# Fourier attention: weighted sums of two tiles in two column groups of one PSUM bank, joined by VectorE

## What was changed

The even tile of a unit goes to partitions 0 to 16 of `av_ps`, the odd one to partitions 32 to 48, so a chunk is summed in two parts. Both are now weighed after place 3, one straight behind the other; only in a unit whose two tiles belong to different chunks (3 units of 27) does the second stay after place 7. At the end of a chunk ScalarE copies the first part to `sums`, and VectorE adds the second part to it from PSUM: after the multiply of place 3 where the chunk ended with a unit's second tile, after the multiply of place 6 where it ended with the first. `read_out`, for which the store and TensorE's first tile of the next chunk wait, is now counted up by VectorE's add.

```diff
-WEIGH_PLACES = (3, 7)
+PAIR_PLACES = (3, 3)
+EDGE_PLACES = (3, 7)
+LANES = 32
...
+        half_out = sem("f_half_out")
...
                         if tile == 0 and not (type(j) is int and j == 0 and w == 0):
                             pe.wait_ge(read_out, 2 * NQ * j + (UT * w + k) // KT)
-                        nc.tensor.matmul(av_ps[0:VW, 0:QC], vv[:, par, tile, :], pow4[:, w % RING, k, :],
-                                         start=(tile == 0), stop=(tile == KT - 1)).then_inc(weighed, 1)
+                        nc.tensor.matmul(av_ps[LANES * k:LANES * k + VW, 0:QC], vv[:, par, tile, :], pow4[:, w % RING, k, :],
+                                         start=(tile < 2), stop=(tile >= KT - 2)).then_inc(weighed, 1)
...
-                                if place in WEIGH_PLACES and not (first and w < 2):
-                                    weigh(j, w - 2, WEIGH_PLACES.index(place))
+                                for k in range(UT):
+                                    edge = UT * (w - 2) % KT == KT - 1
+                                    if place == (EDGE_PLACES if edge else PAIR_PLACES)[k] and not (first and w < 2):
+                                        weigh(j, w - 2, k)
...
-                        nc.scalar.activation(sums[:, ring, :], av_ps[0:VW, 0:QC], ACT.Copy).then_inc(read_out, 1)
+                        nc.scalar.activation(sums[:, ring, :], av_ps[0:VW, 0:QC], ACT.Copy).then_inc(half_out, 1)
...
+                    def add_sums(j, w, k):
+
+                        g = UT * w + k + 1
+                        if g % KT:
+                            return
+                        group = g // KT - 1
+                        ring = group % 2
+                        dve.wait_ge(half_out, 2 * NQ * j + group + 1)
+                        nc.vector.tensor_tensor(sums[:, ring, :], av_ps[LANES:LANES + VW, 0:QC], sums[:, ring, :], ALU.add).then_inc(read_out, 1)
...
                                 nc.vector.scalar_tensor_tensor(prod[:, w % RING], slots[:, place % 3, :, 0:QC], GNORM,
                                                                prod[:, w % RING], ALU.mult, ALU.mult).then_inc(chained, 1)
+                                if c == 2 and not (first and w < 3):
+                                    add_sums(j, w - 3, 1)
+                                if c == 4 and not (first and w < 2):
+                                    add_sums(j, w - 2, 0)
...
+                    add_sums(BH // 2, -1, 1)
```

More of the change, by code:

```diff
@@ L963, in _, with step @@
                         split_rest(0, tile)
-                    def step(j):
+                    def add_sums(j, w, k):
[6 more added lines that the diff above has]
+                        nc.vector.tensor_tensor(sums[:, ring, :], av_ps[LANES:LANES + VW, 0:QC], sums[:, ring, :], ALU.add).then_inc(read_out, 1)
+                    def step(j, first):
                         for w in range(STEP):
@@ L980, in step @@
                                     split_rest(j + 1, w // EVERY)
-                    step(0)
+                    step(0, True)
                     with dve.Fori(1, BH // 2) as j:
-                        step(j)
+                        step(j, False)
+                    add_sums(BH // 2, -1, 1)
             @block.gpsimd
```

## The program it belongs to

```python
diff = q[:, :, :, None, :] - k[:, :, None, :, :]
s = jnp.where(near0, R, jnp.sin(R * safe) / safe)     # safe: diff, or 1 where it is near 0
score = jnp.prod(s, axis=-1)                          # over the 16 dims of a head
a4 = score ** 4
attn = a4 / (jnp.sum(a4, axis=-1, keepdims=True) + EPS)
out = jnp.einsum('bhqk,bhkd->bhqd', attn, v)
```

## Baseline

| | before |
|---|---|
| time, median of 3 (lowest to highest) | 8269.01 us (8263.76 to 8271.77) |
| the profiled execution | 8269.14 us, span 8267.3 us |
| PE busy | 6191.8 us, 75% |
| DVE busy | 6088.4 us, 74% |
| ACT busy | 4350.6 us, 53% |
| POOL busy | 4366.8 us, 53% |

### One profiled run, no edit

The page is one execution under the profiler, slowest core; times in us unless marked ns, Lnnn a source line. Parts: engine busy times, 40 slices in busy tenths (PEclk is TensorE's granted clock), DMA queues, the critical chain, the costliest instruction groups (busy, mean ns, idle before and its releaser), DMA issues. The chain is left out here.

```text
span 8267.3 us, 108173 instructions
## 1 busy us (share of the span) xinstructions
PE 6191.8 (75%) x25869; PEld 2449.2 (30%) x25869; DVE 6088.4 (74%) x6423; ACT 4350.6 (53%) x5646; POOL 4366.8 (53%) x2208
## 2 busy tenths in 40 slices
PE   1111078888888888888888888888888888887778
PEld 1110023333333333333333333333333333332455
DVE  4333078888888888888888888888888888887444
ACT  3333056666666656665556566655666665665111
POOL 1112156666666666666666666666666666665000
PEclk6555589999999999999999999999999999999666
DMA  6668544444444444444444444444444444444010
GB/s 153 171 172 200 183 150 144 143 143 143 143 142 141 142 141 141 141 143 143 142 143 143 143 143 142 143 143 142 144 142 144 142 143 143 146 142 145 24 26 20
DMA packets 303734, 1141.52 MB, mean 138 GB/s; under 512 B 36909, under 2 KB 67860, under 8 KB 288468
## 3 DMA queue, kind: packets, MB, share of 16 engines
q1 hardware_dynamic: 302932, 1132.57, 47.2%
HBM read 796.23 MB, written 343.39 MB: 138 GB/s over the span
## 5 line engine op out<-in xcount | busy, mean ns | idle before, releaser
L974 DVE SCALAR_TENSOR_TENSOR f_prod<-f_slots,f_prod 128x768 f32<-128x768 f32 x5184 | 4918.2, 956 | 1105.6 <-PE f_slots L779 707.0
L779 PE MATMUL f_slots<-f_wq,f_wk 108*128 108x384 f16 x13828 | 3172.5, 334 | 765.5 <-DVE f_prod L974 598.7
L1005 POOL TENSOR_TENSOR f_expo<-f_expo,f_last 128x768 f32<-128x768 f32 x865 | 1574.0, 1820 | 2313.8 <-ACT f_last L876 2313.8
L779 PEld LDWEIGHTS f_slots<-f_wq,f_wk 108*128 108x128 f16 x13828 | 1068.1, 98 | 3252.5 <-DVE f_prod L974 1595.3
L1011 POOL TENSOR_TENSOR f_prod<-f_prod,f_expo 128x768 f32<-128x768 f32 x864 | 1568.6, 1815 | 68.4 <-DVE f_prod L974 68.4
L791 PE MATMUL f_av_ps<-f_pow,f_vv 128*17 128x384 f32 x3456 | 1441.6, 499 | 4.1 <-ACT f_pow L887 4.1
L872 ACT ACTIVATE f_prod<-f_slots 128x768 f32<-128x768 f32 x865 | 701.7, 811 | 1371.2 <-PE f_slots L779 1371.2
L868 ACT ACTIVATE f_expo<-f_slots 128x768 f32<-128x768 f32 x865 | 701.8, 811 | 1189.6 <-PE f_slots L776 1189.5
L776 PE MATMUL f_slots<-f_ex 98*128 98x384 f16 x5190 | 1050.5, 341 | 180.2 <-DMA f_wk<-s_feat 99.0
L883 ACT ACTIVATE f_pow<-f_prod,f_r 128x768 f32<-128x768 f32 x864 | 801.3, 927 | 45.4 <-POOL f_prod L1011 45.4
L994 POOL TENSOR_TENSOR f_uu<-f_uu,f_vb 128x1152 f32<-128x1152 f32 x297 | 781.9, 2633 | 71.9 <-DMA f_vb<-s_ktrig 50.3
(11 more groups left out here) (130 smaller groups left out, 2930.6 us busy)
## 6 DMA issues: line engine op xcount, KB each, us to landing
f_wq<-s_feat SPq DMA_DIRECT2D x195, 648.0 KB
f_wk<-s_feat SPq DMA_DIRECT2D x195, 648.0 KB
s_feat<-f_part SPq DMA_DIRECT2D x396, 288.0 KB, 2.7
f_uu<-s_qtrig SPq DMA_DIRECT2D x301, 216.0 KB
f_vb<-s_qtrig SPq DMA_DIRECT2D x301, 216.0 KB
f_uu<-s_ktrig SPq DMA_DIRECT2D x297, 216.0 KB
f_vb<-s_ktrig SPq DMA_DIRECT2D x297, 216.0 KB
f_odd<-s_qpows SPq DMA_DIRECT2D x66, 576.0 KB
```

Of the source, the lines that this page charges most:

```text
L779: mm = nc.tensor.matmul(slots[:, slot, k, 0:QC], wk[:, par, what, kt], wq[:, par, what, q], start=True, stop=True)
L974: nc.vector.scalar_tensor_tensor(prod[:, w % RING], slots[:, place % 3, :, 0:QC], GNORM, prod[:, w % RING], ALU.mult, ALU.mult).then_inc(c ...
L1005: nc.gpsimd.tensor_tensor(expo[:, w % RING], expo[:, w % RING], last[:], ALU.mult).then_inc(joined, 1)
```

## Measured

The edit cost 4.9% of the run time.

| | before | after |
|---|---|---|
| time, median of 4 (lowest to highest) | 8266.39 us (8248.85 to 8271.77) | 8670.66 us (8666.8 to 8672.47) |
| ratio, 95% interval | | 1.0492 (1.0474 to 1.051) |
| mean granted clock of TensorE over the span | 0.888 | 0.849 |

What follows compares the result with a forecast made beforehand. VectorE's multiplies were held to nearly set the pace. Freed TensorE time -150 us, adds +96 us, and gate waits +50 and +115 us summed to +110 us: about 8380 us, range 8200 to 8560.

Steps and rivals of the forecast that it cites:

- the step on TensorE's freed time: TensorE's shorter sums cut VectorE's waits for filled slots: some 0.35 us, useful in half of 864 units, -150 us.
- What bounds the kernel: Where the change acts, VectorE's multiplies nearly set the pace; its waits for filled slots are 707 us, 0.82 us a unit.
- The overlap: TensorE's two tiles in two column groups: second instruction beside the next tile's first at best, a quarter saved, some 0.35 us.
- The place: Moving a unit's second tile on TensorE from place 7 to 3 costs nothing of its own.
- Adds and gate: At chunk ends: 192 VectorE adds of 0.5 us, +96 us; waits from TensorE standing behind them, +50 and +115 us.
- The strongest way out that it named: Column groups overlap fully, freeing 0.7 us a unit where VectorE waits: 400 us back against 260, near 8130 us; faster 0.21.

## Looking back

### Why the prediction had the direction and not the size

The forecast was slower, 8380 us, with a range of 8200 to 8560; the time is 8670.66 us, outside it. It summed up to +110 us against the kernel before, and the change cost +404. Of the 294 us between them, the step on TensorE's freed time accounts for about four fifths. A unit is two tiles, and while VectorE works on it TensorE fills nine places, 0 to 8, and does the sums between them; 27 units are a round, and there are 32 rounds. "Half clock" below is the time in a round in which TensorE's granted clock was at the lower of its two levels; a plain unit is one without float32 exponent matmuls on TensorE and without a `split_rest` on VectorE.

- **What bounds the kernel.** The prediction held VectorE to set the pace nearly everywhere. That was right: plain units take 6.27 us before and 6.26 us after, though TensorE has less to do in them. VectorE's 707 us of waits for filled slots were spread in the prediction as 0.82 us over every unit; plain units have no such wait that could be given back.
- **The overlap.** Letting the two tiles of a unit run side by side was put at a quarter of a unit's sums, as order is kept. It is a half: the four instructions take 0.83 us where two took 0.82. This error alone would have made the kernel faster.
- **What the freed time is worth. This step failed.** The prediction took every freed microsecond for a gain or nothing, booked -150 us, and put the clock at nothing. In fact the shorter sums cost time. With the overlapped sums alone, without VectorE's adds and the gate behind them, the kernel took 8365.51 us against 8268.56, and half clock went from 13.6 to 31.5 us in 27 units. When TensorE was given an unread matmul of the same size in the second tile's old place, behind place 7, that kernel took 8263.8 us against 8266.67, and half clock was back at 13.6 us. The changed kernel itself, filled up in the same way, took 8584.29 us. So the freed time cost the change about 86 us, and this term is 236 us off. The gain that the prediction looked for is there where the clock holds, 0.31 us in one unit with exponent matmuls and nothing in plain units: with the overlapped sums alone, the units whose time at half clock didn't rise became 3.0 us a round shorter together, about 96 us in all 32 rounds. The units whose time at half clock rose became 6.4 us a round longer, about 206 us, and that is what the prediction lacked. A clock at half rate reaches VectorE because the six float16 matmuls that fill place 1, and the fills behind them, run slower: the six take 2.10 us where they took 1.15, right where VectorE waits. The Trainium skill says in "TensorE: Matmul & The Clock Gate", section "What's actually happening", that "the default state is throttled, and activity releases the throttle"; by that rule TensorE's freed time can cost clock, and the traces with and without the unread matmul agree (31.5 and 13.6 us).
- **The place.** The prediction had moving the second tile from place 7 to place 3 cost nothing of its own. With both at place 3 in one column group the kernel took 8687.34 us against 8268.56, and half clock rose to 27.3 us, with all of TensorE's old work kept. The late place 5 (0.58 us in plain units) is the smaller part of that: of 13.7 us more in a round, 10.7 lie in units whose time at half clock rose. With overlap and the unread matmul behind place 7, nothing of it was left. So the clock is lost by taking work away from place 7; whether it counts that the work is gone or that it is done elsewhere was not separated.
- **Adds and gate. The main cause, seen in time and undersized.** At the end of a chunk VectorE adds the two parts of a sum, and TensorE's first tile of the next chunk waits for it: that is the gate. The prediction had 0.5 us for an add, and for VectorE's wait behind it 0.5 us where the chunk ended with a unit's second tile and 1.2 us where it ended with the first, 261 us in all. With an operation of nearly the same length and the same gate put into the kernel before, nothing else changed, it took 8587.99 us against 8268.56; and the filled-up change is 318 us above the kernel before. The add is 549 ns (105 us in all). Two units at full clock have add and gate together: 1.80 us where a chunk ended with the first tile, 1.40 where it ended with the second. An add without the gate makes a plain unit 0.49 us longer, so the gate costs 1.31 us where 1.2 were forecast, and 0.9 where 0.5 were; the second is the term that was too small. Ninety-six chunk ends of each kind at these prices are an estimated 307 us. In the filled-up change VectorE's idle time before its multiplies is 1328 us against 1106, so the waits are about 220 us where 165 were forecast. Half clock is 20.5 us in 27 units there against 13.6, so the pauses cost some clock too; how much time that makes was not separated.
- **The strongest way out that it named,** full overlap and 8130 us, had its condition met and its time missed by 541 us: the overlap was full, and the freed time was no gain.

So the main cause of the measured +404 us is VectorE's add at the end of a chunk with TensorE's first tile gated behind it, about 318 us; the rest, about 86 us, is TensorE's clock, lost because work was taken from it at place 7. The order in which the two are put in changes little: adds and gate cost 319 us in the kernel before and 305 us on top of the overlapped sums (8670.66 against 8365.51), and the overlapped sums cost 97 us without adds and gate and 83 us on top of them. The direction came out right because adds and gate outweigh the rest, not because the term for the freed time was right: it had the wrong sign.

Taking only the gate away, with four column groups used in turn and adds and overlap kept, gave back 94 us, to 8576.35 us. That is less than the gate costs by the two units above, and the traces show why. The six units with an add became 5.6 us a round shorter, about 180 us in all; the other units became 2.8 us longer, about 90 us, as the clock fell in units where it had held: one with exponent matmuls went from 7.01 us with 0.1 at half clock to 9.60 with 4.6.

### What to carry to other kernels

Work taken from an engine off the critical path isn't free to take: where that engine's clock depends on what it does, as TensorE's did here, the engine may lose more in rate than it gains in time. Look at the granted clock in the stretches where the bounding engine waits for it, and try an unread filler. An operation put on the bounding engine costs its own length, and more where another engine's next work is gated behind it: here 105 us of adds came with about 220 us of waits. Price such a gate at the place where it stands: it cost 1.31 us at one place of a unit and 0.9 at another. Taking the gate away with a second buffer gave back 94 us of 404 here, as part of the gain went into the clock.

### What the runs showed that was not expected

- Two float32 matmuls with 17 columns each in two column groups of one bank run fully side by side, all 128 rows used by both: 0.83 us for four instructions, 0.82 us for two.
- An unread matmul made a kernel faster: 8365.51 us without, 8263.8 us with 766 of them.
- Half clock can rise with no work taken from TensorE: from 13.6 to 27.3 us in 27 units when the second tile only moved from place 7 to place 3, and to 20.4 us when only VectorE's operation and the gate were added.
- Which units lose the clock is steady from round to round: with the overlapped sums alone, unit 1 of a round ran at half clock for 6.8 us in each of 28 rounds, unit 12 in each of them too, for 6.0 us on the mean, and plain unit 4 in none.
- The same move of a tile by four places costs 419 us in one column group, and nothing with overlap and a filler in the old place.
